# A hand-written opening for the first five tiles of a fused graph-convolution and LSTM kernel

### What does this kernel compute?

```python
h = relu(layernorm(x))
# layer 0: two graph convolutions, then LSTMs over windows of 1 to 4 nodes
h = relu(einsum('ts,bsh->bth', adj, h @ Wg0 + bg0))
h = relu(einsum('ts,bsh->bth', adj, h @ Wg1 + bg1))
for p in 1, 2, 3, 4:
    # last hidden state of an LSTM over each window of p nodes
    # replaces the window's last node in h
    h = h.at[:, idx_p, :].set(lstm_last(Wih[p-1], Whh[p-1], bih[p-1], bhh[p-1], windows(h, p)))
x = x + h
# layer 1: normalised adjacency (A + I), linear, batchnorm, relu, linear, batchnorm
x = x + gnn1(relu(layernorm(x)), adj)
```

### Which lines change?

The first five tiles leave the loop of all engines but SyncE and are written out, each engine with an order of its own. ScalarE normalises five tiles directly, even ones into `f_in` and odd ones into a bank of `gates` that is free then, with two buffers of scale and shift. Rows come in eight transfers, LSTM weights in three. Tile 0's aggregate is multiplied entry by entry, its result is copied by VectorE, and 16 products of the identity are added at the start.

```diff
-W_AT = (2, 3, 14, 15, 16, 17, 18)
-DIRECT = 3
+W_AT = (14, 15, 16, 17, 18)
+DIRECT = 5
-        rstd = sb("rstd", [P, TB])
-        shift = sb("shift", [P, TB])
+        rstd = sb("rstd", [P, 2, TB])
+        shift = sb("shift", [P, 2, TB])
-        X_CHUNKS = [1, 1, 2, 2, 2, 4, 4]
+        X_CHUNKS = [1, 1, 1, 1, 2, 2, 4, 4]
+        def ln_buffer(t):
+            return t % 2 if early(t) else 0        # early: t < DIRECT
+        def features(t):
+            odd = gates[:, 0, I_, :].rearrange("p (b d) -> p b d", b=TB)
+            return odd if early(t) and t % 2 else f_in
 # SyncE
+            load_rows(0)
+            load_rows(1)
+            sp.dma_start(graph_sb[:], graph).then_inc(graph_loaded, 16)
+            load_rows(2)
+            sp.dma_start(gcn_b_sb[:], gcn_b.partition_broadcast(P)).then_inc(gcn_b_loaded, 16)
+            load_rows(3)
+            sp.dma_start(w_raw[:, 0:1, :], lstm_w[:, 0:1, :]).then_inc(w_loaded[0], 16)
+            sp.dma_start(lstm_b_sb[:], lstm_b).then_inc(lstm_b_loaded, 16)
+            sp.wait_ge(x_dma[3], 16)
+            load_rows(4)
+            sp.dma_start(w_raw[:, 6:7, :], lstm_w[:, 6:7, :]).then_inc(w_loaded[1], 16)
+            load_rows(5)
+            sp.dma_start(w_raw[:, 1:6, :], lstm_w[:, 1:6, :]).then_inc(w_loaded[2], 16)
+            load_rows(6)
+            load_rows(7)
 # GpSimd
                 pool.wait_ge(ln_stats, n + 1)
-                if isinstance(n, int) and n <= DIRECT:
-                    at_least(pool, f_ready, n)
+                if early(n):
+                    at_least(pool, f_ready, n - 1)
+                elif isinstance(n, int) and n == DIRECT:
+                    pool.wait_ge(f_ready, n)
                 else:
                     pool.wait_ge(xn_ready, n - DIRECT)
             layernorm_rstd(0)
             layernorm_rstd(1)
+            layernorm_rstd(2)
+            weights_lo(0)
+            layernorm_rstd(3)
+            layernorm_rstd(4)
+            first_cell(0)
+            weights_lo(1)
+            layernorm_rstd(5)
+            layernorm_rstd(6)
 # ScalarE
+            for t in range(3):
+                normalise(X[:, t:t + 1, :], t)
+            copy_aggregate(1)
+            weights_hi(0)
+            sequence_hi(0)
+            copy_aggregate(2)
+            normalise(X[:, 3:4, :], 3)
+            act.wait_ge(bias_ready, 1)
+            first_gates(0)
+            weights_hi(1)
+            sequence_hi(1)
+            copy_aggregate(3)
+            normalise(X[:, 4:5, :], 4)
             skewed_loop(act, convolutions, 6)
 # VectorE
+            for t in range(3):
+                layernorm_sums(t)       # wait for the rows, halves, variance, hand_over
+            dve.wait_ge(agg_done, 1)
+            nc.vector.tensor_copy(agg[:], ps[:, 0, :]).then_inc(agg_ready, 1)
+            dve.wait_ge(row_bias_done, 1)
...
+            dve.wait_ge(x_dma[chunk_of(3)], 16)
+            halves(3, range(2))
+            dve.wait_ge(row_bias_ready, 1)
+            first_layer(0)
+            halves(3, range(2, TB))
...
+            second_features(0)
+            variance(3)
+            first_layer(1)
+            hand_over(3)
+            dve.wait_ge(lstm_b_loaded, 16)
+            nc.vector.tensor_tensor(lstm_bias[:], lstm_b_sb[:, 0, :], lstm_b_sb[:, 1, :], ALU.add
+                                    ).then_inc(bias_ready, 1)
+            sequence_lo(0)
+            dve.wait_ge(x_dma[chunk_of(4)], 16)
+            halves(4)
+            second_features(1)
+            variance(4)
+            hand_over(4)
+            dve.wait_ge(x_dma[chunk_of(5)], 16)
+            halves(5)
+            first_layer(2)
+            variance(5)
+            sequence_lo(1)
+            hand_over(5)
+            second_features(2)
+            first_layer(3)
+            normalise(5)
+            layernorm_sums(6)
+            dve.wait_ge(x_dma[chunk_of(7)], 16)
+            convolutions(DIRECT, 0, 5)
 # TensorE
+            pe.wait_ge(ident_ready, 2)
+            for _ in range(16):
+                nc.tensor.matmul(ps[:, 7, 2 * P:3 * P], ident[:], ident[:], start=True, stop=True)
             pe.wait_ge(graph_loaded, 16)
+            for b in range(TB):
+                if b < TB - 1:
+                    pe.wait_ge(f_entry_ready, b + 1)
+                else:
+                    pe.wait_ge(f_ready, 1)
+                m = nc.tensor.matmul(ps[:, 0, b * P:(b + 1) * P], f_in[:, b, :], adjT_mov, start=True, stop=True)
+            m.then_inc(agg_done, 1)
...
+            first_features(0)
...
+            first_aggregate(1)
+            second_features(0)
+            first_features(1)
+            second_aggregate(0)
+            first_aggregate(2)
+            second_features(1)
+            pe.wait_ge(w_ready, 1)
+            first_gates(0)
+            first_features(2)
+            second_aggregate(1)
+            first_aggregate(3)
+            second_features(2)
+            first_features(3)
+            first_aggregate(4)
             skewed_loop(pe, convolutions, 5)
```

More of the change, by code:

```diff
@@ L203, in gnn_kernel @@
         gcn_b_loaded = sem("gcn_b_loaded")
-        x_dma = [sem(f"x_dma{k}") for k in range(7)]
+        x_dma = [sem(f"x_dma{k}") for k in range(8)]
         x_ready = sem("x_ready")
-        lstm_loaded = sem("lstm_loaded")
+        w_loaded = [sem(f"w_loaded{k}") for k in range(3)]
+        lstm_b_loaded = sem("lstm_b_loaded")
         lin_loaded = sem("lin_loaded")
@@ L227, in gnn_kernel @@
         xn_ready = sem("xn_ready")
+        f_entry_ready = sem("f_entry_ready")
         f_ready = sem("f_ready")
@@ L307, in tanh1, with early, skewed_loop @@
             return gates[:, 0, F_, :] if isinstance(t, int) and t == NT - 1 else ps[:, 7, :]
[L309 to L315, removed]
+        def early(t):
+            return isinstance(t, int) and t < DIRECT
+        def ln_buffer(t):
[3 more added lines that the diff above has]
+            return odd if early(t) and t % 2 else f_in
+        def skewed_loop(engine, body, n_stages, peeled=DIRECT):
+            for i in range(DIRECT, peeled):
+                body(i, 0, n_stages - 1)
             with engine.Fori(peeled, NT) as i:
@@ L365, in _, with load_rows @@
         def _(sp):
-            t = 0
-            for k, n in enumerate(X_CHUNKS):
+            def load_rows(k):
+                t, n = sum(X_CHUNKS[:k]), X_CHUNKS[k]
                 sp.dma_start(X[:, t:t + n, :], x[:, t:t + n, :]).then_inc(x_dma[k], 16)
[L369 to L375, removed]
+            load_rows(0)
[13 more added lines that the diff above has]
+            load_rows(7)
             for k, n in enumerate(X_CHUNKS):
@@ L410, in rstd_and_shift @@
             def rstd_and_shift(n):
-                nc.gpsimd.tensor_tensor(rstd[:], var_eps[:], mhalf[:], ALU.pow).then_inc(rstd_done, 1)
+                u = ln_buffer(n)
+                nc.gpsimd.tensor_tensor(rstd[:, u, :], var_eps[:], mhalf[:], ALU.pow).then_inc(rstd_done, 1)
                 pool.wait_ge(rstd_done, n + 1)
-                nc.gpsimd.tensor_tensor(shift[:], neg_mean[:], rstd[:], ALU.mult).then_inc(ln_ready, 1)
+                nc.gpsimd.tensor_tensor(shift[:, u, :], neg_mean[:], rstd[:, u, :], ALU.mult).then_inc(ln_ready, 1)
             def weights_lo(k):
@@ L420, in weights_lo, with first_cell @@
                                         ALU.subtract).then_inc(w_ready, 1)
+            def first_cell(t):
+                pool.wait_ge(ifg_ready, 2 * (t + 1))
+                at_least(pool, tanh_ready, t)
+                nc.gpsimd.tensor_tensor(cell1, gates[:, 1, I_, :], gates[:, 1, G_, :], ALU.mult).then_inc(c_ready, 1)
             layernorm_rstd(0)
             layernorm_rstd(1)
+            layernorm_rstd(2)
[6 more added lines that the diff above has]
+            layernorm_rstd(6)
             def convolutions(i, first, last):
@@ L433, in convolutions @@
                 if first <= 4 <= last:
[L434 to L438, removed]
+                    first_cell(i - 4)
                 if last >= 5:
@@ L446, in convolutions @@
                 if isinstance(i, int) and i in W_AT:
[L447 to L450, removed]
+                    weights_lo(len(W_EARLY) + W_AT.index(i))
+            with pool.Fori(DIRECT, NT - 2) as i:
                 convolutions(i, 0, 5)
@@ L514, in weights_hi @@
                 m = W_ORDER[k]
-                if k == 0:
-                    act.wait_ge(lstm_loaded, 32)
+                act.wait_ge(w_loaded[k], 16)
                 nc.scalar.activation(w_hi[:, m, :], w_raw[:, m, :], ACT.Copy).then_inc(w_hi_ready, 1)
             def normalise(rows, n):
+                u = ln_buffer(n)
                 act.wait_ge(ln_ready, n + 1)
-                at_least(act, agg_done, n)
+                at_least(act, agg_done, n - 1 if early(n) else n)
                 for b in range(TB):
-                    a = nc.scalar.activation(f_in[:, b:b + 1, :], rows[:, :, b * P:(b + 1) * P], ACT.Relu,
```

(140 more changed lines are left out.)

### What does the profiler show before the change?

The page is one execution under the profiler, slowest core; times in us unless marked ns, Lnnn a source line. Parts: engine busy times, 40 slices in busy tenths (PEclk is TensorE's granted clock), DMA queues, the critical chain, the costliest instruction groups (busy, mean ns, idle before and its releaser), DMA issues.

```text
span 445.7 us, 8770 instructions
## 1 busy us (share of the span) xinstructions
PE 402.0 (90%) x2317; PEld 327.5 (73%) x2317; DVE 330.2 (74%) x866; ACT 317.7 (71%) x626; POOL 239.7 (54%) x250
## 2 busy tenths in 40 slices
PE   2799999998999999999999999997699987869964
PEld 1578888876688888999999899996677644423343
DVE  3788999786667576766566676668889999857766
ACT  3557777776977776876687787774388877869544
POOL 2446666678565555555455565557887887200000
PEclk9999999999999999999999999999899999989988
DMA  7710000000000000000000000000000000000018
GB/s 266 312 25 1 0 0 0 1 1 0 1 0 0 1 1 0 0 1 0 1 1 0 1 2 0 1 1 0 2 0 1 1 1 0 0 0 1 0 52 325
DMA packets 3625, 11.20 MB, mean 25 GB/s; under 512 B 784, under 2 KB 1168, under 8 KB 3216
## 3 DMA queue, kind: packets, MB, share of 16 engines
q1 hardware_dynamic: 3600, 10.90, 6.5%
HBM read 6.71 MB, written 4.19 MB: 24 GB/s over the span
## 4 chain that ended last, share of the span: by engine, by line
PE 53%; DVE 20%; issue 14%; ACT 5%; POOL 5%; DVEq 1%; DMA 1%; POOLq 0%; ACTq 0%
PE ps L947 14%; PE ps L949 13%; PE ps L948 13%; PE ps L941 8%; PE ps L968 3%; DVE st L652 2%; DVE X L869 2%; DVE gates L805 2%; DVE half L658 2%; DVE st L888 2%; POOL gates L473 2%; PE ps L1061 1%; ACT f_in L524 1%; ACT gates L529 1%; POOL rstd L412 1%
## 5 line engine op out<-in xcount | busy, mean ns | idle before, releaser
L529 ACT ACTIVATE gates<-ps,lstm_bias 128x512 f32<-128x512 f32 (+2 forms) x264 | 139.4, 567 | 42.3 <-PE ps L949 38.3
L805 DVE TENSOR_TENSOR gates<-gates 128x336 f32<-128x336 f32 (+2 forms) x72 | 50.9, 707 | 57.0 <-ACT gates L547 57.0
L947 PE MATMUL ps<-h_hi,w_hi 128*128 (+3 forms) x264 | 86.2, 327 | 1.9 <-ACT gates L529 1.9
L948 PE MATMUL ps<-h_lo,w_hi 128*128 (+3 forms) x264 | 83.7, 317 | 0.0
L949 PE MATMUL ps<-h_hi,w_lo 128*128 (+3 forms) x264 | 83.7, 317 | 0.0
L947 PE MATMUL ps<-rec_hi,w_hi 128*128 (+3 forms) x240 | 80.2, 334 | 3.2 <-DVE rec_lo L751 3.2
L949 PE MATMUL ps<-rec_hi,w_lo 128*128 (+3 forms) x240 | 79.0, 329 | 0.0
L948 PE MATMUL ps<-rec_lo,w_hi 128*128 (+3 forms) x240 | 78.8, 328 | 0.0
L466 POOL TENSOR_TENSOR rec_lo<-gates,rec_hi 128x256 f32 (+5 forms) x48 | 44.5, 927 | 40.1 <-DVE rec_hi L809 40.1
L947 PEld LDWEIGHTS ps<-h_hi,w_hi 128*128 128x128 f32 x264 | 50.3, 190 | 7.5 <-issue 2.4
L473 POOL TENSOR_TENSOR gates<-gates 128x256 f32<-128x256 f32 (+2 forms) x48 | 46.2, 963 | 12.2 <-ACT gates L529 11.5
(11 more groups left out here) (102 smaller groups left out, 759.6 us busy)
## 6 DMA issues: line engine op xcount, KB each, us to landing
out<-X SPq DMA_DIRECT2D x6, 512.0 KB, 2.7
X<-x SPq DMA_DIRECT2D x2, 1024.0 KB, 13.9
c<-lstm_w SPq DMA_DIRECT2D x1, 1792.0 KB, 10.1
X<-x SPq DMA_DIRECT2D x3, 512.0 KB, 8.6
out<-X SPq DMA_DIRECT2D x4, 256.0 KB, 2.1
X<-x SPq DMA_DIRECT2D x2, 256.0 KB, 2.8
graph_sb<-graph SPq DMA_DIRECT2D x1, 256.0 KB, 4.2
lin_sb<-lin_w SPq DMA_DIRECT2D x2, 128.0 KB, 2.2
```

The source lines that it names most:

```text
L529: nc.scalar.activation(dst, ps[:, k_bank, 0:n], func, bias=bias).then_inc(done, 1)
L805: nc.vector.tensor_tensor(gates[:, q, O_, 0:n], gates[:, q, O_, 0:n], gates[:, q, G_, 0:n], ALU.mult).then_inc(hid_ready, 1)
L947: nc.tensor.matmul(out_at, w_hi[:, m, w], hi, start=start, stop=False)
L948: nc.tensor.matmul(out_at, w_hi[:, m, w], lo, start=False, stop=False)
```

### How long did it take before?

| | |
|---|---|
| time, median of 3 | 447.71 us (447.37 to 448.1) |
| profiled execution | 447.52 us, span of its instructions 445.7 us |
| busy over the span | TensorE 90%, VectorE 74%, ScalarE 71%, GpSimd 54% |
| TensorE busy in 0-10, 10-20, 20-25, 25-30, 30-35 us | 1.52, 7.30, 3.80, 4.75, 5.00 us |
| VectorE busy in the same stretches | 3.23, 7.34, 4.93, 3.83, 4.38 us |
| granted TensorE clock, whole span | 0.982 of full speed |
| chain that ended last | TensorE 53%, VectorE 20%, issue 14%, ScalarE 5%, GpSimd 5% |

### What was expected?

TensorE, without a gap from 25.25 us at 5.61 us a tile, was taken to bound the kernel. Gate products 1 7.0 us earlier, less a stall of 2.7 us, gave -4.3 us: 443.4 us, range 440.8 to 446.0.

### Did it help?

New time over old: 0.9958, so close to no change.

The changed kernel takes 446.68 us (median; 448.17 us for the kernel before beside it). The ratio is 0.9958, 95% interval 0.9946 to 0.997: on 447.71 us that is 1.9 us less, between 1.3 and 2.4 (the two medians alone differ by 1.5). The direction was forecast, the size was not: 443.4 us was the forecast, 4.3 us less, and the time lies above its range of 440.8 to 446.0. The span of the profiled execution went from 445.7 to 445.0 us.

A forecast was written before the change was run, and what follows sets the result against it.

The forecast's parts named there:

- the opening: Kernel start up to gate products 1: these start near 24.1 us against 31.09, 7.0 us earlier.
- the stall: TensorE ahead of gate products 2: VectorE falls behind, products start at about 32.4 us instead of 36.70, costing 2.7 us.
- Whatever the opening saves by then carries to the end: After the first tiles: the 4.3 us left is kept, since nothing later is changed but the moment.
- The forecast's other side: Opening: VectorE's in-order list waits for the small LSTM bias transfer or later rows; 7 us lost gives 450; slower 0.07.
- the other half of that worry: Opening: ScalarE's serial list delays the aggregates too; part of the same slower case, 450 at 7 us lost, chance 0.07.

### Why was the forecast right on the opening and the stall, and too high on the gain?

**The main cause of the measured outcome.** Gate products k are TensorE's products for the LSTM gates of tile k; where they start shows how far the kernel is ahead. The hand-written opening starts gate products 1 at 24.63 us instead of 30.84, 6.21 us earlier, and two things take back 3.8 us of that within two tiles. TensorE stands still for 1.95 us ahead of gate products 2, because VectorE is behind; this costs 2.20 us (7.81 from products 1 to 2, less the 5.61 that a tile takes). Then the granted clock falls to half, 0.52 over 33.5 to 37 us, and the same tile's work takes 7.23 us instead of 5.61: 1.62 us. 6.21 - 2.20 - 1.62 = 2.39 us, and gate products 3 are in fact at 39.67 instead of 42.06. That the half clock is a cost of its own was shown by filling the gap: with 8 unneeded products in it the clock stayed at 1.00 and gate products 3 came at 38.09 us. Matched instruction by instruction, the two traces keep the 2.39 us within 0.1 us up to 300 us.

**The opening: right in its times, incomplete in its reasons.** It was said that the rows of the third tile and the late start of the aggregate hold the opening back, that gate products 0 would come near 16 us and gate products 1 near 24.1. They came at 16.55 and 24.63. The lead at products 1 was put at 7.0 us and is 6.21; a quarter of a microsecond of the difference comes from reading the two starts in different views. The forecast did not name the 16 products of the identity at the start: without them gate products 1 came at 26.27 us, so 1.64 of the 6.21 us are theirs. No run took the other parts of the opening apart.

**The stall: right, its exact start partly luck.** It was said that VectorE falls behind and holds gate products 2 to about 32.4 us, a cost of 2.7 us. They started at 32.44, behind the low part of the sequence on VectorE, after 1.95 us of standing still, at a cost of 2.20. Two errors cancelled: VectorE began the statistics of tile 7 at 27.85 us and not near 27.4, and needed 3.78 us from there to the low part and not 4.41, for the forecast had carried over a wait of 0.56 us for TensorE that did not come back. With three quarters of one statistics and one normalisation left out on VectorE (1.4 us) the stall was 1.00 us and the products started at 31.61.

**The step that failed: "Whatever the opening saves by then carries to the end."** The forecast took the lead left behind the stall to reach the end. At gate products 2 the lead was 4.01 us, close to the forecast of 4.3 (nearly all of the 0.3 is the difference of views). The forecast priced the stall at its own length and let TensorE go on at 5.61 us a tile. It did not go on so, since its clock fell. Before, the clock was 1.00 here, with TensorE busy without a gap from 25 us on, so no row of before had a price for a gap in this place. One had it in another: in the second layer of the kernel before, TensorE stands still for 3.48 us, and the granted clock behind that is 0.50 from 396.7 to 398.2 us and 0.88 in the mean over 390 to 404 us (a row of TensorE's timeline and two stretches):

```profile
395.22 8.97 PE L1047 MATMUL ps<-y,lin_sb 128*128 128x512 f32 x16 [3.48 <-ACT y L622]
...
396.70:398.20 1.50, 1.50 (x3) 0.76 (x3) 0.00 (x0) 1.50 (x4) 0.00 (x0) 0.50 0.00 0
...
390.00:404.00 14.00, 10.52 (x20) 3.43 (x18) 8.56 (x23) 10.44 (x16) 1.09 (x2) 0.88 0.00 0
```

So a gap that one forecasts is a reason to ask for the clock behind it. The term left out, put at nothing, is 1.62 us. It was shown apart from the stall: with 8 unneeded products in the gap, gate products 2 waited for VectorE just as long (32.39 us), the clock stayed at 1.00, gate products 3 came at 38.09, and the time was 0.9918 of before instead of 0.9958, on 447.71 us 3.7 us less rather than 1.9. The changed kernel traced a second time had the fall again (gate products 3 at 39.64), so it was no accident of the one execution.

The Trainium skill (TensorE: Matmul & The Clock Gate, "What's actually happening") says that a gate sets the engine's clock by how busy it has recently been, and that it has only two levels. The traces agree on the two levels: the 128x512 product took 0.63 us at half clock and 0.40 outside. On the first point they agree in part: half clock came behind the standing still in both traces of the changed kernel, and did not in the kernel without the 16 products.

**What stays open.** Without the 16 products at the start the kernel had gate products 2 at 34.06 us, behind a stall of 1.93 us, and no fall of the clock. So a gap of this length can lower the clock and need not; what decides was not settled. That version took 0.996 of before (0.9937 to 0.9983), with the products 0.9958 (0.9946 to 0.997): what they won, 1.62 us at gate products 2, is as much as the fall took.

**The rest of the lead.** Of the 2.39 us the traced execution kept 0.7 to its end and the second one 1.5. The first still has 2.35 us where TensorE resumes behind the standstill of 3.48 us in the second layer (392.87 us, before 395.22), the second 2.09 (393.13). Half clock follows there in the kernel before and in the changed one, and in the first trace it is where most of the rest goes (1.2 us by 401 us): from 390 to 404 us the mean clock was 0.76 in the first trace of the changed kernel, 0.88 in the second, and 0.88 before. The changed kernel shows both values, so this part is scatter as far as the traces show, and the measured 1.9 us (1.3 to 2.4) agrees with 2.39 only at the edge. The fall of the clock in the opening explains 1.62 us of the 2.4 us between forecast and result, and the overestimated lead 0.3; the remaining 0.5 is of the size of that scatter and was not shown apart.

**The rival that did not come.** The forecast's other side, VectorE held up by the small LSTM bias transfer or by the later rows, did not happen: VectorE took the bias at 15.63 us and had no wait for a transfer after the first. ScalarE's list, the other half of that worry, held TensorE up for 0.41 us ahead of tile 4's aggregate.

### What carries over to other kernels?

A start that is moved forward is worth what the next engine can follow: look for the first engine that falls behind, and price its stall on the engine that sets the end as the gap, plus what the clock does behind it, at both of its levels. A gap in TensorE's work that cannot be closed may be worth filling with products nobody needs, here 8 of them for some 1.6 us at the next tile. And a step moved ahead in one engine's list must be checked for a ring through the others' lists: one such ring made a tile take 6.9 us instead of 5.6.

### What did the runs show of the hardware that was not expected?

A standstill of TensorE of under 2 us (1.95 and 1.92) was followed by half clock in both traced executions of the changed kernel; one of 1.93 us in the version without the 16 products was not, nor was one of 1.00 us with less work on VectorE. At half clock the engine's busy time stays full (3.50 of 3.50 us), so busy shares alone do not show the loss; the granted clock (0.52) and the number of instructions (14, and 24 with the gap filled) do.
